# Position attention: VectorE scales the outputs before it splits the maxima, and the first half of the outputs is turned one slot later

**Profile.** One profiled execution on the slowest core, in us unless ns is written; L12 is line 12 of the kernel. 1 busy time (PEld: TensorE's weight loads), 2 busy tenths in 40 slices (PEclk: granted clock), 3 DMA queues, 4 the chain that ended last, 5 costly groups with the idle time before them and its releaser, 6 DMA issues. The chain is left out here.

```text
span 2387.8 us, 50588 instructions
## 1 busy us (share of the span) xinstructions
PE 2115.9 (89%) x15981; PEld 988.4 (41%) x15981; DVE 1828.7 (77%) x5653; ACT 1281.0 (54%) x2639; POOL 785.8 (33%) x830
## 2 busy tenths in 40 slices
PE   5699899759999983999999999999999965999998
PEld 4588457624444430233333333333333322444443
DVE  6699345478888865788888888888888836888886
ACT  6655245323333321677777777777777752333332
POOL 3444112113443433233333333333332211343443
PEclk7799999979999995899999999999999996999999
DMA  7000000120000000111111111111111100000000
GB/s 219 1 0 0 1 1 2 38 103 0 0 0 0 0 2 27 47 47 47 42 47 47 46 43 44 46 41 44 46 47 42 47 23 16 27 18 26 18 26 27
DMA packets 87275, 77.41 MB, mean 32 GB/s; under 512 B 32574, under 2 KB 77470, under 8 KB 86446
## 3 DMA queue, kind: packets, MB, share of 16 engines
q1 hardware_dynamic: 87094, 75.13, 10.8%
HBM read 49.34 MB, written 25.73 MB: 31 GB/s over the span
## 5 line engine op out<-in xcount | busy, mean ns | idle before, releaser
L1412 DVE CUSTOM_DVE_ANT_0 b_biased<-b_s_ps,b_bias_tab 128x512 bf16<-128x512 f32 x1024 | 665.5, 687 | 166.8 <-PE b_s_ps L1554 146.1
L1295 ACT ACTIVATE b_probsT<-b_t_ps,b_s_unscale 128x512 f32<-128x512 f32 x1024 | 648.0, 686 | 221.0 <-PE b_t_ps L1574 216.2
L1860 ACT ACTIVATE part_f<-experts__f,gscaled_f 128x256 f32<-128x256 f32 x512 | 215.0, 471 | 426.6 <-PE experts__f L2111 426.6
L2111 PE MATMUL experts__f<-w_hi_f,xT_hi_f 128*128 128x512 f16 x1024 | 391.8, 383 | 0.0
L2111 PE MATMUL experts__f<-w_lo_f,xT_hi_f 128*128 128x512 f16 x1024 | 390.5, 381 | 0.0
L2111 PE MATMUL experts__f<-w_hi_f,xT_lo_f 128*128 128x512 f16 x1024 | 390.2, 381 | 0.0
L1815 POOL TENSOR_TENSOR pair_f<-part_f 128x512 f32<-128x512 f32 x128 | 166.5, 1301 | 439.2 <-ACT part_f L1860 439.2
L1591 PE MATMUL b_o_ps<-b_probsT,b_v_sb 128*32 128x512 f32 x2048 | 275.4, 609 | 30.4 <-DVE b_o_tok L1443 27.1
L1973 DVE SCALAR_TENSOR_TENSOR acc_f<-experts__f,gscaled_f,acc_f 128x256 f32<-128x256 f32 x384 | 185.8, 484 | 73.2 <-PE experts__f L2111 60.5
L1554 PE MATMUL b_s_ps<-b_k_stacks,b_q_stacks 48*128 48x512 f16 x1024 | 204.1, 395 | 31.7 <-DMA b_k_stacks<-b_probsT 19.1
L1567 PE MATMUL b_t_ps<-b_q_stacks,b_k_stacks 52*128 52x512 f16 x1024 | 197.5, 382 | 9.2 <-ACT b_probsT L1295 7.4
(11 more groups left out here) (246 smaller groups left out, 3637.1 us busy)
## 6 DMA issues: line engine op xcount, KB each, us to landing
b_q_stacks<-b_q_parts SPq DMA_DIRECT2D x384, 32.0 KB, 1.8
b_k_stacks<-b_k_parts SPq DMA_DIRECT2D x384, 32.0 KB, 1.8
xres<-in_x_dram SPq DMA_DIRECT2D x16, 512.0 KB, 4.2
b_q_parts<-b_parts SPq DMA_DIRECT2D x32, 256.0 KB, 2.0
b_k_parts<-b_parts SPq DMA_DIRECT2D x32, 256.0 KB, 2.0
out_dram<-xres SPq DMA_DIRECT2D x16, 512.0 KB, 2.9
b_bias_tab<-b_ext SPq DMA_DIRECT2D x1, 4352.0 KB, 12.5
w_f<-in_few_dram SPq DMA_DIRECT2D x2, 2048.0 KB
```

The lines of the kernel that those rows point to most:

```text
L1295: act.activation(probsT[:, kt, 2 * hp + e, :], bank(t_ps, e, t)[:, :], ACT.Exp, scale=s_unscale[:, 0:1]).then_inc(exp_done, 1)
L1412: dve.tensor_tensor_reduce(out=biased[:, t % 2, e, :], in0=bank(s_ps, e, t)[:, :], in1=bias_tab[:, window * S:(window + 1) * S], scale=1.0 ...
L1860: act.activation(part[:, j % 2, e - 4, :], main[n][:, h * D:(h + 1) * D], ACT.Copy, scale=gscaled[:, par, j, e:e + 1]).then_inc(scalar_fre ...
L2111: ins = pe.matmul(main[n][:, :], xs[:, par, j, k, :], ws[:, k, n * 512:(n + 1) * 512], start=(m == 0), stop=(m == 3 * KD - 1))
```

**Timings so far.**

- time, median of 3 runs: 2390.89 us (2390.13 to 2392.83)
- the profiled execution's own time: 2389.6 us
- its span in the profile: 2387.8 us
- busy, share of the span: PE 89%, PEld 41%, DVE 77%, ACT 54%, POOL 33%
- clock granted to TensorE, mean: 0.949 of full speed
- clock granted in 1120 to 1400 us, inside the attention: 0.99
- busy in these 280 us: PE 264.51, DVE 232.95, ACT 216.36, POOL 95.58 us

**Computes.**

```python
def _L0_attn_b_ref(x, W_in, b_in, W_out, b_out, rel_emb):
    b, s, e = x.shape                       # 16, 512, 256
    h, d = (NUM_HEADS, HEAD_DIM)            # 16, 16
    pos = jnp.arange(s)
    diff = jnp.clip(pos[None, :] - pos[:, None] + MAX_POSITION - 1, 0, MAX_POSITION - 1)
    emb = rel_emb[diff]
    bias = jnp.broadcast_to(emb.reshape(h, s, s)[None], (b, h, s, s))
    qkv = x @ W_in + b_in
    q, k, v = jnp.split(qkv, 3, axis=-1)
    q, k, v = (split(q), split(k), split(v))
    scores = jnp.einsum('bhqd,bhkd->bhqk', q, k) / jnp.sqrt(jnp.float32(d)).astype(x.dtype)
    attn = jax.nn.softmax(scores + bias, axis=-1)
    out = jnp.einsum('bhqk,bhkd->bhqd', attn, v)
    out = out.transpose(0, 2, 1, 3).reshape(b, s, e)
    return out @ W_out + b_out
...
x = x + _L0_attn_b_ref(_layernorm(x, axis=-1), ...)
```

**Change tried.** On VectorE, in the slot after a group, the reciprocal and the scaling of the outputs are issued ahead of the three operations that split and turn the maxima, instead of behind them. The turn of the first half of the previous batch's outputs (oT0) goes from slot 7 to slot 8; every reader of `misc` keeps its place in the order.

```diff
-        USES = {"qk2": (0, 2), "qk3": (4, 6), "oT0": (7,), "v0": (10, 12), "xT0": (13,), "v1": (14, 16), "xT1": (17,),
+        USES = {"qk2": (0, 2), "qk3": (4, 6), "oT0": (8,), "v0": (10, 12), "xT0": (13,), "v1": (14, 16), "xT1": (17,),
                 "qk0": (18, 20), "oT1": (21,), "qk1": (22, 24), "out0": (26, 28), "out1": (30, 31)}
...
+                    if of_group(kind, t, NORM):
+                        g = group_of(t, NORM)
+                        n = b * 4 + (t - NORM) // GROUP
+                        o_view = o_ps[:, :].rearrange("p (q h d) -> p q h d", q=QT, h=HG)
+                        dve.wait_ge(o_turned, n + 1)
+                        dve.reciprocal(recip[:, :, :], o_view[:, :, :, HD]).then_inc(recip_done, 1)
...
+                        dve.wait_ge(recip_done, n + 1)
+                        dve.tensor_tensor(
+                            o_tok[:, :, g * HG * HD:(g + 1) * HG * HD].rearrange("p q (h d) -> p q h d", h=HG),
+                            o_view[:, :, :, 0:HD], recip[:, :, :].unsqueeze(3).broadcast_to([P, QT, HG, HD]),
+                            ALU.mult).then_inc(o_scaled, 1)
                     if of_group(kind, t, GROUP):
                         g = group_of(t, GROUP)
                         n = b * 4 + (t - GROUP) // GROUP
...
                         dve.transpose(max_turned[:, g % 2, :], max_cols[:, :, :, :, :].rearrange("p a e h q -> p (a e h q)")
                                       ).then_inc(max_ready, 1)
-                    if of_group(kind, t, NORM):
...
-                            o_view[:, :, :, 0:HD], recip[:, :, :].unsqueeze(3).broadcast_to([P, QT, HG, HD]),
-                            ALU.mult).then_inc(o_scaled, 1)
```

More of the change, by code:

```diff
@@ L1415, in slot @@
                                                      accum_out=q_max[:, g % 2, e, hp, qt:qt + 1]).then_inc(max_done, 1)
[L1416 to L1429, removed]
                     if of_group(kind, t, NORM):
@@ L1446, in slot @@
                             ALU.mult).then_inc(o_scaled, 1)
+                    if of_group(kind, t, GROUP):
+                        g = group_of(t, GROUP)
+                        n = b * 4 + (t - GROUP) // GROUP
+                        dve.wait_ge(max_done, n * (2 * GROUP) + 2 * GROUP)
+                        need(dve, max_ready, n)
+                        dve.tensor_scalar(max_cols[:, 0, :, :, :], q_max[:, g % 2, :, :, :], 1.0 / UNIT, None,
+                                          ALU.mult).then_inc(max_split, 1)
+                        dve.wait_ge(max_split, n * 2 + 1)
+                        dve.scalar_tensor_tensor(max_cols[:, 1, :, :, :], q_max[:, g % 2, :, :, :], 1.0 / UNIT,
+                                                 max_cols[:, 0, :, :, :], ALU.mult, ALU.subtract).then_inc(max_split, 1)
+                        dve.wait_ge(max_split, n * 2 + 2)
+                        need(dve, max_written, 16 * (n - 1))
+                        dve.transpose(max_turned[:, g % 2, :], max_cols[:, :, :, :, :].rearrange("p a e h q -> p (a e h q)")
+                                      ).then_inc(max_ready, 1)
                     for j in range(2):
```

**After the run.** The changed kernel takes 2357.4 us (median of 4 runs, 2357.1 to 2357.82); the kernel before took 2391.86 us beside it (2390.13 to 2394.79).

The account below looks back on a forecast made before the run. In the attention TensorE was taken as the fullest engine, held up in places by VectorE. Slot 8's 20 us plus 5 us behind other groups, less 7 us given back, make net 18 us: 2373 us, between 2362 and 2384.

Parts of the forecast that it names:

- the main cause: At a group's first weighted sum, TensorE waits for the scaled outputs: 24.5 us over 40 waits in 860 us.
- the cause named for slot 8: In slot 8 GpSimd's first rounding of oT holds VectorE's first maxima operation: 0.90 us there, median 0.17.
- the collision named for the norms: GpSimd's output bias addition (2.37 us) moves towards VectorE's norms of slot 11 and may hold them.
- the one on the other three groups: Behind the other 47 groups: perhaps 0.1 us saved each, 5 us, since VectorE is itself behind after the 0.43 us wait.
- The term for slot 8: Weighted sum's wait in slot 8, once per batch: 15 batches times about 1.3 us saved, 20 us.
- the term given back: Slots 9 and 11: ScalarE's copy and GpSimd's bias addition together cost 0.5 us per batch, 7 us.
- ScalarE's moved copy: ScalarE's copy of oT0 delays the exponentials of slot 9; 0.5 us per batch together with the bias addition.
- The feared case: Bias addition costs its whole 2.37 us in 15 batches, delaying next input's turns: 36 us, about 2405 us; slower 0.05.
- The maxima leave later at no cost: In the other groups the maxima leave 0.65 us later; no wait for them shows, so that is free.

**Why the prediction was right about the main cause and too small in its sum.**

**The main cause.** Most of the gain, about 31 of 35 us, came from the first weighted sum of a group no longer waiting for the scaled outputs: TensorE's idle time before these sums fell from 30.4 to 0.8 us. Some 9 us more came from the turn leaving slot 7, and about 4 went back. With VectorE's order alone the kernel took 2360.4 us, 31.0 us less than before; with the move of the turn to slot 8 alone it took 2366.5, 24.9 us less; with both 2357.4. They overlap because in slot 8, where the wait was 1.21 us, each breaks the same chain: GpSimd's rounding of the turned outputs made VectorE's first operation on the maxima 0.90 us long, and the scaling stood behind it. With the old order and the old slot, holding only the rounding back until the maxima were turned saved 14.5 us, with the operation at 0.17 us and the wait at 0.47.

**The forecast: faster, by 18 us, to 2373 us, in 2362 to 2384.** The direction held, and so did the cause named for slot 8 (VectorE held by GpSimd) and the collision named for the norms. The measured 34.5 us lie beyond the range. Three terms were mis-sized. The step that failed together with its reason is the one on the other three groups, 5 us where 12 came. The term for slot 8 was too small by 7.5 us, 4.5 of them from the clock, and the term given back was too large by 3 us.

**Slot 8: forecast 1.3 us per batch, 20 us. Measured 1.54 us per batch, 23 us, and 4.5 us of clock.** I took the wait of 1.21 us and a little more. Slot by slot, the move of the turn gave 0.59 us in slot 7, where TensorE had done it while VectorE stood idle, and slots 8 to 10 gave 0.95 us. That 1.3 lies near 1.54 is in part luck: the wait itself was worth less than its length, and the sum did not name slot 7. I had also left out a consequence: in three of the batches the clock fell to 1.2 GHz behind the 1.21 us wait and the batch lost 1.5 us, 4.5 us in all. In the kernel after, and in all four experiments, where no wait for the scaled outputs is longer than 0.6 us, the clock does not fall between 975 and 1913 us.

**The other three groups: forecast 0.1 us each, 5 us. Measured 0.30, 0.22 and 0.27 us, about 0.77 us per batch, 12 us.** This was the false step: I had said that behind the group after which the weighted sum waited 0.43 us, VectorE is itself behind and swallows the gain. It was not behind. It waited for TensorE there too, for 0.17 and 0.14 us ahead of the scores of slots 2 and 4, and both waits are gone in the kernel after: slots 1, 2 and 3 took 1.80, 1.58 and 1.79 us before and take 1.57, 1.55 and 1.59. Behind the other two groups, for which the forecast gave no reason, VectorE's wait for the scores of the third slot fell from 0.45 to 0.25 us and from 0.50 to 0.05. Over the whole execution VectorE's waits for scores fell by 34.7 us, from 146.1 to 111.4. The new order costs VectorE 0.17 us in slot 0 itself (1.31 us from the last maximum to the next operation on scores, and 1.14 before), which is inside the 0.30. With VectorE's order alone these groups saved the same 0.76 us, with the move of the turn alone nothing.

**Given back: forecast 0.5 us per batch, 7 us. Measured 0.40 us in slots 11 and 12, all of it from GpSimd's bias addition; of ScalarE's moved copy no more than 0.05 us shows.** The collision came as forecast: VectorE's first norm took 0.8 us in 13 of the 14 inner batches, 0.41 before. With the bias addition put behind the norms it took 0.41 us in all, and the kernel 2349.8 us. The copy had been feared for the exponentials behind it: slots 8 to 10 saved 0.95 us with the turn moved and 1.00 with VectorE's order alone. Against the 0.40 us stand 0.12 us won in slots 13 to 15, so the net is about 4 us.

**The sum by the measured terms:** 23 + 4.5 + 12 - 4 = 35.5 us, beside 35.4 us by which the attention shrank. The feared case, in which the bias addition falls fully on the norms (36 us), did not come: the first norm began when about 0.65 us of the addition were left, and took 0.4 us longer.

**The maxima leave later at no cost**, as forecast: no wait of TensorE for them appears in the list of waits of the trace after.

That the rounding holds the maxima has a rule behind it. The Trainium skill, in SBUF — State Buffer, section SBUF: two separate sides, says that VectorE and GpSimd share one pair of ports under an exclusive lock, held for a whole instruction, and that VectorE needs it for operations in a two-port performance mode or, against a GpSimd operation that reads SBUF, with two SBUF inputs. The traces agree: in the kernel before, the held operation, which began at 1449.70 us, ended at 1450.60, when GpSimd's rounding ended at 1450.57; with VectorE's order alone changed, the reciprocal and the scaling, which read PSUM, took 0.25 and 0.42 us beside the rounding, as in that kernel's other groups. The mode of an operation is in no trace here, so that the maxima run in a two-port mode is not shown.

**What to carry to other kernels.**

When one operation of VectorE takes several times its median in one place only, lay GpSimd's timeline beside it before counting the work ahead of a late result: if the two end together, try moving either one, as both moves paid here, one of them by adding a wait. Issue first what another engine waits for, and put work with a slack of several slots behind it. In two engines that feed each other slot by slot, do not write a gain off by saying that the second engine is behind: read its waits in the next slots first, since waits of 0.2 to 0.5 us, once per group, came to 12 us here. A clash that is moved away can come back elsewhere: the same rounding moved one slot later brought the bias addition onto the norms.

**What the runs showed of the hardware.**

- A wait of TensorE of about 1.2 us was followed by 3.4 us at 1.2 GHz in 3 of 15 batches; in one of the three, its matmuls had been busy 17.50 of the 19 us before at full clock. After the same wait the clock stayed up in the other twelve. Why it fell in these three is not settled. With the wait at 0.47 us or less it stayed up in all, in the kernel after and in the four experiments.
- Being held by GpSimd shows as a longer operation, not as a wait: 0.90 us for 16 columns that take 0.17. In the first batch of the kernel after, the same operation met the bias addition and took 1.92 us; it began at 954.44 us and ended at 956.36, GpSimd at 956.33. With the addition put behind the norms its longest was 0.17 us:

```profile
953.99 2.34 POOL L1237 TENSOR_TENSOR xres<-xres,b_b_o 128x1024 f32<-128x1024 f32 x1
954.44 1.92 DVE L1438 TENSOR_SCALAR b_max_cols<-b_q_max 128x16 f16<-128x16 f32 x1
```

```profile
L1438 DVE TENSOR_SCALAR b_max_cols<-b_q_max x64: 162/165/171, 951.3 to 1888.5; 128x16 f16<-128x16 f32 x64
```

- A held operation does not lose all that was left of GpSimd's. A norm of 256 columns takes 0.41 us. Those that met the bias addition with 0.31 to 0.67 us of it left, in the kernel after and with the move of the turn alone, took 0.46 to 0.82 us and ended 0.15 us behind it each time; the 16 columns of the maxima ended 0.03 us behind GpSimd. One norm that met the last 0.08 us took its usual 0.41.
